# Second attention of a fused two-layer block: early rows ahead of late rows, and copies, sums and residual rows in other places

**Trace summary.** One profiled execution on the slowest core, in us unless ns is written; L12 is line 12 of the kernel. 1 busy time (PEld: TensorE's weight loads), 2 busy tenths in 40 slices (PEclk: granted clock), 3 DMA queues, 4 the chain that ended last, 5 costly groups with the idle time before them and its releaser, 6 DMA issues.

```text
span 256.3 us, 4445 instructions; the slowest of 8 cores (252.2 to 256.3 us)
## 1 busy us (share of the span) xinstructions
PE 232.9 (91%) x1568; PEld 169.3 (66%) x1568; DVE 177.0 (69%) x410; ACT 135.3 (53%) x392; POOL 117.3 (46%) x120
## 2 busy tenths in 40 slices
PE   7969997999999999999999899999959999977591
PEld 3647674676666666666676699988736767655391
DVE  1383798758887898989859577697673356812944
ACT  2451657164746464646352946665533567652493
POOL 0000166573976868686940013011999996020200
PEclk9995999999999999999999999999997999979998
DMA  6899917604040000070000000000000000000001
GB/s 171 208 246 347 322 77 233 263 10 156 9 156 0 4 1 0 0 262 27 0 4 0 1 3 0 3 0 0 3 0 3 0 1 3 0 4 0 0 3 41
DMA packets 5318, 16.39 MB, mean 64 GB/s; under 512 B 816, under 2 KB 1712, under 8 KB 4656
## 3 DMA queue, kind: packets, MB, share of 16 engines
q1 hardware_dynamic: 4720, 12.95, 16.4%
q0 software_dynamic: 432, 3.15, 3.6%
q10 hardware_dynamic: 144, 0.01, 0.0%
HBM read 15.84 MB, written 0.26 MB: 63 GB/s over the span
## 4 chain that ended last, share of the span: by engine, by line
PE 66%; DVE 10%; issue 7%; ACT 7%; DMA 4%; SPq 2%; POOL 2%; POOLq 1%; DVEq 0%; ACTq 0%
PE banks L667 11%; PE banks L814 8%; PE banks L700 7%; PE banks L682 7%; PE banks L829 4%; DMA late<-in_wqT 4%; ACT arena_r L1062 3%; PE banks L719 3%; PE banks L981 3%; PE banks L628 3%; PE banks L870 2%; PE banks L711 2%; PE banks L996 1%; PE banks L642 1%; PE banks L646 1%
## 5 line engine op out<-in xcount | busy, mean ns | idle before, releaser
L509 POOL TENSOR_TENSOR arena<-arena 128x128 f32<-128x128 f32 (+1 forms) x64 | 48.5, 771 | 44.5 <-DVE arena L1444 43.9
L1062 ACT ACTIVATE arena<-banks 128x512 f32<-128x512 f32 (+3 forms) x69 | 29.9, 459 | 62.8 <-PE banks L682 36.6
L667 PE MATMUL banks<-arena 128*128 128x128 f32 (+3 forms) x128 | 44.2, 442 | 0.3 <-issue 0.3
L1138 ACT ACTIVATE arena<-banks,arena 128x128 f32<-128x128 f32 (+1 forms) x64 | 33.6, 533 | 8.7 <-DVE arena L1427 8.7
L1427 DVE TENSOR_REDUCE arena<-banks 128x1 f32<-128x128 f32 (+1 forms) x64 | 29.4, 482 | 10.6 <-PE banks L668 10.3
L541 POOL TENSOR_TENSOR late<-late,arena 128x2048 f32<-128x2048 f32 x6 | 25.5, 4247 | 9.1 <-DVE x_tok L1356 8.8
L682 PE MATMUL banks<-consts,arena 128*128 128x128 f32 x160 | 26.3, 280 | 1.5 <-POOL arena L509 1.0
L682 PEld LDWEIGHTS banks<-consts,arena 128*128 128x128 f32 x160 | 16.8, 141 | 13.7 <-issue 7.1
L814 PE MATMUL banks<-arena_r 128*128 128x256 f32 x160 | 22.4, 286 | 1.3 <-POOL arena_r L574 1.3
L814 PEld LDWEIGHTS banks<-arena_r 128*128 128x128 f32 x160 | 20.4, 192 | 2.0 <-POOL arena_r L574 1.8
L667 PEld LDWEIGHTS banks<-arena 128*128 128x128 f32 x128 | 19.9, 191 | 1.9 <-issue 1.0
(11 more groups left out here) (164 smaller groups left out, 480.8 us busy)
## 6 DMA issues: line engine op xcount, KB each, us to landing
late<-in_owT SPq DMA_DIRECT2D x4, 512.0 KB, 14.3
late<-in_wqT SPq DMA_DIRECT2D x4, 384.0 KB, 9.8
arena<-in_wkvT SPq DMA_DIRECT2D x2, 512.0 KB, 10.4
arena_r<-in_gate_codes POOLq DMA_DIRECT2D x1, 1024.0 KB, 7.5
arena_r<-in_up_codes POOLq DMA_DIRECT2D x1, 1024.0 KB, 9.2
arena_r<-in_down_codes POOLq DMA_DIRECT2D x1, 1024.0 KB, 11.2
late<-in_fp_up SPq DMA_DIRECT2D x1, 1024.0 KB, 4.9
late<-in_fp_down SPq DMA_DIRECT2D x1, 1024.0 KB, 5.1
```

The source lines that it names most:

```text
L509: pool.tensor_tensor(probs_q, probs_q, weight[:, hh, q:q + 1].broadcast_to([P, PROBS[q]]), ALU.mult)\
L667: pe.matmul(to[:, o:o + wide], qT[:, hh, q * P:(q + 1) * P], kT[:, hh, 0:wide], start=True, stop=False)
L1062: copy = lambda to, src, scale=1.0: act.activation(to, src, ACT.Copy, scale=scale)
L1138: act.activation(probs_of(hh, q), scores_bank[i][:, QOFF[q]:QOFF[q] + wide], ACT.Exp, bias=nmax[:, hh, q:q + 1], scale=1.0, accum_out=psum ...
```

**Old kernel.**

| what | number |
|---|---|
| time, median of 2 runs | 259.51 us (257.99 to 261.03) |
| the profiled execution's own time | 258.08 us |
| its span, slowest core (core 6) | 256.3 us |
| busy over the span: PE, DVE, ACT, POOL | 91%, 69%, 53%, 46% |
| 188.50 to 202.00 us: PE busy, granted clock | 10.73 us, 0.87 |
| 202.00 to 224.80 us: PE busy, DVE busy, ACT busy, granted clock | 21.47 us, 13.52 us, 15.62 us, 1.00 |
| 224.80 to 243.00 us: PE busy, granted clock | 12.75 us, 0.91 |
| chain that ended last, share of the span | PE 66%, DVE 10%, ACT 7%, issue 7% |

**Task.**

```python
x = _layernorm(x + _L0_attn_ref(x, ...))          # latent attention with rotary parts, 16 heads
x = _layernorm(x + _L0_ffn_ref(x, ...))           # gated feed-forward, integer codes and scales
x = _layernorm(x + _L1_attn_ref(x, L1_attn_w_qkv, L1_attn_w_out))
x = _layernorm(x + _L1_ffn_ref(x, ...))           # weights rounded to 4-bit codes in blocks of 32, gelu

def _L1_attn_ref(x, w_qkv, w_out):
    q, k, v = split(x @ w_qkv)                    # 16 heads of 16
    scores = einsum('bqhd,bkhd->bhqk', q / 4, k)
    attn = softmax(where(causal_mask, scores, -1e10))
    return einsum('bhqk,bkhd->bqhd', attn, v).reshape(b, s, 256) @ w_out
```

**Modification.** In each pair early rows now come first and late rows second, on TensorE and in VectorE's maxima, and the identity products with the masks stand together behind the score products. In `columns` all four score products come first, then the diagonals. The early rows' two mask products become one.

Ahead of the loop, `queries_out(1)` stands before `spread_queries(0)`, the copies of the spread banks are dealt out anew (ScalarE eleven, VectorE five), and the waits follow them by the constants `STACKS_A`, `STACKS_D`, `KEYS_COPIED` and `QUERIES_COPIED`. The first copy of own tokens goes to ScalarE.

The residual rows (`own_rows`) leave the loop: they are made after it, straight into the banks of the output projection, which accumulates on them, and the statistics and the normalisation read those banks. ScalarE's inversion of the sums moves from behind the exponentials of an even pair to behind the copies of the maxima of the odd pair after it, and VectorE's product with it likewise. `fp4_back` moves wholly into the loop: parts 0 to 3 with pairs 2 to 5, and parts 4 to 7 at pair 7. The copied maxima now go to rows of `q_stack` at 2n + e rather than n.

```diff
--- before.py
+++ after.py
@@ -79,7 +79,11 @@
 AMAX_PARTS = 4
 BACK_PARTS = 4
 OFFSET_PARTS = 4
-BACK_AT = {4: (0,), 5: (1,), 6: (2,), 7: (3,)}
+BACK_AT = {2: (0,), 3: (1,), 4: (2,), 5: (3,), 7: (4, 5, 6, 7)}
+
+
+STACKS_A, STACKS_D = (5, 7, 10, 11), 5
+KEYS_COPIED, QUERIES_COPIED = (5, 6, 9, 11), 8
 NB = 2048 // BS
 ROUND = 1.5 * 2.0 ** 22
 FP4_MAX = 6.0
...
@@ -914,10 +916,10 @@
             pe.wait_ge(z.xT_ready, 2)
             keys_out(1)
             pe.wait_ge(z.q_second, 1)
+            queries_out(1)
             pe.wait_ge(z.stacks_a, 2)
             pe.wait_ge(z.stacks_d, 2)
             spread_queries(0)
-            queries_out(1)
             pe.wait_ge(z.k_second, 2)
             spread_keys(1)
             pe.wait_ge(z.stacks_a, 4)
@@ -925,34 +927,36 @@
             spread_queries(1)
 
             def own_rows():
-                pe.wait_ge(z.v_ready, 2)
+
                 for t in range(TOT):
                     for c in range(2):
-                        last = pe.matmul(bank[7][:, t * D:(t + 1) * D], selpad[:, c, :], x_tok[:, 2 * t + c, :],
-                                         start=(c == 0), stop=(c == 1))
-                last.then_inc(z.own_out, 1)
+                        pe.matmul(bank[t][:, 0:D], selpad[:, c, :], x_tok[:, 2 * t + c, :], start=(c == 0), stop=False)
 
             def late(n):
 
                 if n < HG:
-                    pe.wait_ge(z.stacks_a, 4 + n + 1)
-                    pe.wait_ge(z.stacks_d, 4 + n + 1)
+                    pe.wait_ge(z.stacks_a, STACKS_A[n])
+                    pe.wait_ge(z.stacks_d, STACKS_D)
+                if n:
+                    pe.wait_ge(z.maxed, 2 * n)
+                for e in range(2):
+                    pe.matmul(late_rows[:, e], q_stack[:, 2 * n + e, P:2 * P], k_stack[:, n, :], start=True, stop=False)
+                for e in range(2):
+                    last = pe.matmul(late_rows[:, e, 2 * P:4 * P], ident_bf, ownrow_bf, start=False, stop=True)
+                last.then_inc(z.rows_out, 1)
+
+            def early(n):
                 if n:
                     pe.wait_ge(z.maxed, 2 * n - 1)
+                else:
+                    pe.wait_ge(z.stacks_a, KEYS_COPIED[1])
+                if n < HG:
+                    pe.wait_ge(z.stacks_a, STACKS_A[n])
+                    pe.wait_ge(z.stacks_d, STACKS_D)
                 for e in range(2):
-                    pe.matmul(late_rows[:, e], q_stack[:, 2 * n + e, P:2 * P], k_stack[:, n, :], start=True, stop=False)
-                    last = pe.matmul(late_rows[:, e, 2 * P:4 * P], ident_bf, ownrow_bf, start=False, stop=True)
-                last.then_inc(z.rows_out, 1)
-
-            def early(n):
-                if n:
-                    pe.wait_ge(z.maxed, 2 * n)
-                else:
-                    pe.wait_ge(z.stacks_a, 6)
-                for e in range(2):
-                    pe.matmul(early_rows[:, e], q_stack[:, 2 * n + e, 0:P], k_stack[:, n, 0:2 * P], start=True, stop=False)
-                    last = pe.matmul(early_rows[:, e], ident_bf, ownrow_bf, start=False, stop=True)
-                last.then_inc(z.rows_out, 1)
+                    pe.matmul(early_rows[:, e], q_stack[:, 2 * n + e, 0:P], k_stack[:, n, 0:2 * P], start=(e == 0), stop=False)
+                pe.matmul(early_rows, ident_bf, ownrow_bf.unsqueeze(1).broadcast_to([P, 2, 2 * P]), start=False, stop=True)\
+                    .then_inc(z.rows_out, 1)
 
             def maxima_T(n):
 
@@ -960,7 +964,7 @@
                 if n:
                     pe.wait_ge(z.max_kept, 2 * n)
                 else:
-                    pe.wait_ge(z.stacks_a, 7)
+                    pe.wait_ge(z.stacks_a, KEYS_COPIED[2])
                     pe.wait_ge(g.cleared, 6)
                 for t in range(TOT):
                     last = pe.transpose(max_bank[:, t * P:(t + 1) * P], max_cols[:, n % 2, t, :], ident)
@@ -972,16 +976,18 @@
                 if n:
                     pe.wait_ge(z.exped, 2 * n - 1)
                 else:
-                    pe.wait_ge(z.stacks_a, 8)
-                    pe.wait_ge(z.stacks_d, 7)
-                diagonals = owncol_bf.unsqueeze(1).broadcast_to([P, 2, OWN])
-                for j, to in enumerate((front, back[:, 0], back[:, 1, :, 0:SPAN[2]], back[:, 1, :, SPAN[2]:SPAN[1]])):
+                    pe.wait_ge(z.stacks_a, KEYS_COPIED[3])
+                blocks = front, back[:, 0], back[:, 1, :, 0:SPAN[2]], back[:, 1, :, SPAN[2]:SPAN[1]]
+                for j, to in enumerate(blocks):
                     if j == 1 and n:
                         pe.wait_ge(z.exped, 2 * n)
-                    pe.matmul(to, k_stack[:, n, j * P:(j + 1) * P], q_stack[:, 2 * n:2 * n + 2, j * OWN:TO], start=True, stop=False)
-                    last = pe.matmul(to[:, :, 0:OWN], ident_bf, diagonals, start=False, stop=True)
-                    if j in (0, TT - 1):
-                        last.then_inc(z.columns_out, 1)
+                    pe.matmul(to, k_stack[:, n, j * P:(j + 1) * P], q_stack[:, 2 * n:2 * n + 2, j * OWN:TO],
+                              start=(j < TT - 1), stop=False)
+                diagonals = owncol_bf.unsqueeze(1).broadcast_to([P, 2, OWN])
+                pe.matmul(blocks[0][:, :, 0:OWN], ident_bf, diagonals, start=False, stop=True).then_inc(z.columns_out, 1)
+                for j, to in enumerate(blocks[1:], 1):
+                    last = pe.matmul(to[:, :, 0:OWN], ident_bf, diagonals, start=False, stop=(j != TT - 2))
+                last.then_inc(z.columns_out, 1)
 
             def weighted(i):
 
@@ -989,7 +995,7 @@
                 if i:
                     pe.wait_ge(z.ctx_ready, i)
                 else:
-                    pe.wait_ge(z.own_kept, 1)
+                    pe.wait_ge(z.v_ready, 2)
                 for j in range(TT):
                     for r in range(HG):
                         h = HG * i + r
@@ -1002,25 +1008,23 @@
                 pe.wait_ge(z.ctx_kept, i + 1)
                 pe.matmul(sums_bank1, den_rows, ctx1[:, i, :], start=True, stop=True).then_inc(z.sums_out, 1)
 
+            early(0)
             late(0)
-            early(0)
             for n in range(HN):
                 if n + 1 < HN:
-                    late(n + 1)
+                    early(n + 1)
                 if n == 0:
-                    pe.wait_ge(z.stacks_d, 8)
+                    pe.wait_ge(z.stacks_a, QUERIES_COPIED)
                     values_out(0)
                 maxima_T(n)
                 if n + 1 < HN:
-                    early(n + 1)
+                    late(n + 1)
                 if n >= 2 and n % 2 == 0:
                     weighted(n // 2 - 1)
                 if n == 1:
                     pe.wait_ge(z.v_ready, 1)
                     values_out(1)
                 columns(n)
-                if n == 1:
-                    own_rows()
                 if n >= 2 and n % 2 == 0:
                     sums_out(n // 2 - 1)
 
@@ -1029,12 +1033,13 @@
                 for t in range(TOT):
                     for i in groups:
                         last = pe.matmul(bank[t][:, 0:D], ctx1n[:, i, t * P:(t + 1) * P], wo1[:, i, :],
-                                         start=(i == 0), stop=(i == NG - 1))
+                                         start=False, stop=(i == NG - 1))
                     if i == NG - 1:
                         last.then_inc(z.proj_out, 1)
 
 
             pe.wait_ge(z.maxed, 2 * HN - 1)
+            own_rows()
             projected(range(NG - 2))
             weighted(NG - 1)
             projected((NG - 2,))
@@ -1044,7 +1049,6 @@
 
 
 
-            pe.wait_ge(m2.res_done, TOT)
             for t in range(TOT):
 
                 pe.wait_ge(m2.ln_done, t + 1)
@@ -1248,8 +1252,14 @@
                 copy(q_stack.rearrange("p (c r e) t -> p c r e t", c=KD, e=2)[:, :, r, :, half * P:(half + 1) * P],
                      q_spread_bank[r].rearrange("p (c e t) -> p c e t", c=KD, e=2)).then_inc(z.stacks_a, 1)
 
+            def own_kept(half):
+                act.wait_ge(z.own_T, half + 1)
+                copy(xoT[:, :, half * P:(half + 1) * P],
+                     own_bank.rearrange("p (k t) -> p k t", k=KD)[:, :, half * P:(half + 1) * P]).then_inc(z.ownT_d, 1)
+
             act.wait_ge(g.consts_rest, 16)
             inputs_kept(0)
+            own_kept(0)
             inverse_deviation(f1, 1, TT, 1)
             high_keys(0)
             high_queries(0)
@@ -1258,19 +1268,22 @@
             keys_stacked(0, 0)
             keys_stacked(0, 1)
             high_keys(1)
+            high_queries(1)
+            queries_stacked(0, 0)
             queries_stacked(0, 2)
-            queries_stacked(0, 3)
-            high_queries(1)
             keys_stacked(1, 0)
             keys_stacked(1, 1)
+            queries_stacked(1, 1)
+            queries_stacked(1, 3)
             keys_stacked(1, 2)
+            queries_stacked(1, 2)
             keys_stacked(1, 3)
 
             def maxima_kept(n):
```

(83 more changed lines are left out.)

**Effect.** The kernel now needs 4.1% less time.

The changed kernel takes 249.63 us (median of 11 runs, 245.6 to 270.44), the kernel before 257.84 us in the same comparisons (10 runs). The ratio is 0.9585, 95% interval 0.9534 to 0.9635: faster by 4.15%, where 251.0 on 258.1 us had meant 2.8%. In some executions single cores or a whole die ran at a lower granted clock; the ratio leaves these runs out, and the five that stay took 245.6 to 248.1 us. The forecast's low end of 247.5 us was too high for four of these five.

The account below looks back on a forecast made before the run. TensorE was taken to set the pace in the second attention and its tail. The terms -4 - 2 + 1.8 - 2.8 - 0.3 = -7.3 us from 258.1 us led to a forecast of 251.0 us, range 247.5 to 255.5.

Parts of the forecast that it names:

- The opening: Ahead of the second attention's loop: value products no longer wait for VectorE's query copies, so first maxima transposes come 4 us earlier.
- The loop: Second attention's head pairs: own-row products leave, logarithm and exponential move behind the maxima copies; 2 us gained in all.
- a later front block: In each loop pair: the front block's diagonal comes behind all four products, delaying the first exponentials by about 0.4 us.
- a later maximum: In each loop pair: the late maximum, 1.2 us of the 1.8, is now the one ahead of the transposes.
- The tail: Behind the loop: own-row products stand ahead of the last weighted sums, beside projections that took 2.97 us; 1.8 us lost.
- The stage ahead of the last: Before the feed-forward stage: two residual additions go and block transposes leave the stretch ahead of GpSimd's cast; start 2.8 us earlier.
- VectorE's own-token copy: Ahead of the second attention stage: VectorE's copy of own tokens gives 0.3 us.
- The way in which it could have ended slower: Each of eight pairs waits 0.9 us more for the late maximum, 0.6 for the front block: about 263 us; chance 0.04.

**Why the prediction was right in its direction and too small in its size.**

The forecast was 251.0 us, in a range of 247.5 to 255.5, by a sum of -7.3 us (which gives 250.8). The five stretches from the first row scores of the second attention to the last stage gained 10.5 us on the median core, and the kernel came out at 0.9585 (0.9534 to 0.9635) of the time before, which is 247.4 us for the execution that the forecast started from. The direction was right, the size was 3.2 us short, and nearly all of that lies in two steps: the gain in the loop over head pairs and the loss in the tail behind it. "Pair 3" below means the start of that pair's column products, the second form of the scores.

**The main cause.** Four moves took work out of the way of TensorE, which paces this part. Each was put back alone. The largest was ScalarE's inversion of the sums, 0.39 + 0.42 us three times in the loop, with VectorE's product that uses it. It used to stand between the exponentials of a pair and the copies of the maxima that release the next column products. With both put back there alone, the loop was 0.69 + 1.97 = 2.66 us longer. The tail was 1.57 us longer, because TensorE then waited 2.10 us ahead of the last column products and its clock fell on seven of eight cores. Together that is 4.2 us. With the old copies of the spread banks alone, 3.4 us were lost; with the old block transposes alone, 2.25 us; with the residual rows (own rows) back in the loop, 0.5 us (1.79 - 1.73 + 0.47).

These four make 10.4 us, close to the whole gain, but part of that agreement is chance. Between pairs 3 and 7 the inversion alone costs 1.97 us, where the whole change gained 1.22. The parts act on one another: grouping the masks behind the column products makes the exponentials start later, and whatever stands behind them on ScalarE then costs TensorE more. TensorE's waits ahead of the column products of pairs 3, 5 and 7 show it. They were 0.51 + 0.52 + 1.72 = 2.75 us in the kernel before, 1.33 us with all changes but the grouped masks, 1.76 us in the changed kernel, and 3.90 us there with the inversion put back. So seen from the kernel before, moving the inversion took at most 1.4 us off these waits and spared a fall of the clock worth 1.65 us, an estimate of about 3 us, much like the copies. The inversion was not moved alone in the kernel before.

That early rows come first is no gain in the loop: with late rows first the loop was 0.41 us shorter. It helps in the opening alone, where the median core was 2.3 us slower without it.

**The opening, forecast 4 us.** The step said that TensorE stands behind VectorE's two copies and then runs the value products at half clock, and that both go. Measured: 3.7 us (10.01 to 6.29). Core 6 of the kernel before:

```profile
192.16 3.48 PE L870 MATMUL banks<-late,xT 128*128 128x256 f32 x8 [1.27 <-DVE arena_r L1665]
```

In the changed kernel the wait is gone, and the same products took 1.89 us on this core; with the old copies back TensorE waited 2.15 us for VectorE and took 3.60 us (core 7). So the wait was read rightly, and the size is near. The half clock went only in part, and core 6 hides it. Before, six of the eight cores were at half clock already in the row scores, and waited 0.55 us, not 1.27, ahead of the values, which then took 3.78 us. In the changed kernel the clock still fell in the row scores, on seven of eight cores, and on five of them the values took 2.2 to 3.1 us. Core 0 of the changed kernel:

```profile
184.95 1.41 PE L943 MATMUL banks<-arena_r 128*128 128x512 f32 x2
...
187.49 3.08 PE L872 MATMUL banks<-late,xT 128*128 128x256 f32 x8
```

Core 5 alone kept full clock. It made these two row scores in 0.81 us and the opening in 5.03 us, where the other seven took 6.03 to 7.36 us. On the median core the values began 1.7 us sooner behind the first row scores and took 1.5 us less. On core 6 they began at 190.44 us, not near 188.7 as forecast. Left out of the step was that the new row order shares in the gain. With late rows first TensorE waits 0.94 us for a maximum over 1024 columns ahead of the values, and on five of eight cores the opening took 8.5 to 8.7 us.

**The loop, forecast 2 us. This step was mis-sized.** It took 3.8 us less (2.55 + 1.22). The gains in it were named: 1.78 us for the own rows (1.79 measured with them back) and three rounds of 0.81 us for the inversion, 2.4 us (2.66 measured with it put back). From these 4.2 us the forecast took off 2.2 us, without adding them up, for a later front block and a later maximum. These charges were wrong. The front block, whose exponentials come first, does start 0.35 us later, close to the 0.4 us named. But the last exponentials, which come behind it, start only 0.18 us later, while TensorE is free 0.22 us earlier. With the masks put back between the products the loop got 0.48 us longer, not shorter. The new row order, with the long maximum last, was a real charge, of 0.41 us over the whole loop.

**The tail, forecast 1.8 us lost. This step missed a second effect.** The own rows did cost 1.73 us there (4.54 us from pair 7 to the last weighted sums, 2.81 with them in the loop). But the old stretch was 4.66 us long because the clock was at half: on six of eight cores the first products of the output projection took 2.97 to 3.63 us, on two 1.95 us, and these two cores had the stretch in 3.01 us. The forecast took 2.97 us as their price without reading the clock of that stretch. So 1.73 us were lost, 1.65 us came back by the clock, and 0.20 us by the grouped masks, which is what the tail lost with the masks put back; the balance is a gain of 0.12 us. Two windows of the kernel before show the clock, core 5 and then core 6, both from about the start of the last column products, ahead of which both had waited 1.72 us:

```profile
224.00:228.00 4.00, 4.00 (x48) 2.99 (x48) 0.13 (x1) 1.41 (x2) 1.89 (x1) 1.00 0.03 6
```

```profile
226.00:230.00 4.00, 3.78 (x13) 2.97 (x14) 0.44 (x1) 1.57 (x3) 1.89 (x1) 0.58 0.03 6
```

The last number but two is the granted clock: 1.00, or 2.4 GHz throughout, on core 5; 0.58, so mostly 1.2 GHz, on core 6. The wait itself, on core 6 of the kernel before and then of the changed one:

```profile
226.22 0.50 PE L981 MATMUL banks<-arena_r 128*128 128x512 f32 x1 [1.72 <-ACT arena_r L1062]
```

```profile
218.75 0.86 PE L984 MATMUL banks<-arena_r 128*128 128x512 f32 x4 [1.38 <-ACT arena_r L1066]
```

In the changed kernel the projections take 1.89 us on all eight cores. The shorter wait comes from the inversion: with it put back the wait is 2.10 us. The grouped masks work against it, as without them it is 0.99 us. The added own-row products have no part in it: with those back in the loop the wait was 1.38 us and the clock stayed up on all eight. The Trainium skill, "TensorE: Matmul & The Clock Gate", section "HAM oscillation — how this bites in real kernels", tells of this pattern, in which waits between bursts of products (there for a DMA) let the clock drop and the next burst starts slow. Here the trace agrees, with 1.89 us against 2.97 us for the same eight products, the one at full clock and the other mostly at half.

**The stage ahead of the last, forecast 2.8 us.** The step said that the additions go, and that the block transposes and the cast behind them no longer hold the last stage. Measured 2.90 us (12.03 to 9.13), of which 2.25 by the transposes and 0.47 by the additions, each put back alone. Right.

**VectorE's own-token copy, forecast 0.3 us.** From the key products to the first row scores the gain was 0.09 us, with other moves in the same stretch. The copy was not tried by itself, so why it gave less stays open.

**The way in which it could have ended slower**, a late maximum and a front block that delay every pair by 1.5 us together, did not come: the row order with its late maximum costs 0.41 us over the whole loop, and grouping the masks, with the later front block, gained 0.48 us.

**What to carry to other kernels.**

Where two engines hand one another small results each round, look for work that stands ahead of the instruction that releases the pacing engine, and put it behind: 0.8 us put back by one place cost 4.2 us here, more than any other part. Before a long matmul group is taken as a price, read the granted clock of its stretch on several cores: if it is low, ask which wait made it so, since a change to that wait moves the group too. A delay of an early output costs only what it adds to the last one that the next step needs. And a part priced by putting it back into the changed kernel is priced beside all the other changes: its price can be larger than what it gave on the way there.

**What the runs showed of the hardware that was not expected.**

- In the tail a small difference in the wait decided the clock, and not in the same way on each core. Ahead of the last column products TensorE waited 1.38 us in the changed kernel and in four of the experiments, and the clock fell there on none of the 40 cores (nor on the eight with 0.99 us). At 1.72 us (the kernel before) it fell on six of eight, at 2.10 us (inversions put back) on seven of eight, with the same instructions and the same wait on the cores where it stayed. A fall cost 1.5 to 1.7 us there. The length of one wait is not the whole of it: ahead of the first row scores of the changed kernel TensorE waited only 0.80 to 0.84 us, and the clock fell on seven of eight cores.
- Identity masks grouped behind four score products shorten the block by 0.22 us against masks between them (0.93 and 1.15 us from the first product to the next one behind the block), with the same number of products and weight loads.
- Normalising straight from the accumulation banks is dearer than from SBUF: 1.08 us for two tiles in the changed kernel (L1369), 0.69 us before (L1356). The difference of 0.39 us accounts for what dropping two additions of 0.42 us gave, 0.47 us and not 0.84. Statistics cost the same from either, 0.40 to 0.43 us.
